# The row of column numbers for the marks: fp32 in PSUM in place of fp16 in SBUF

**Trace summary.** The page is one execution under the profiler, slowest core; times in us unless marked ns, Lnnn a source line. Parts: engine busy times, 40 slices in busy tenths (PEclk is TensorE's granted clock), DMA queues, the critical chain, the costliest instruction groups (busy, mean ns, idle before and its releaser), DMA issues. The chain is left out here.

```text
span 6718.9 us, 171421 instructions
## 1 busy us (share of the span) xinstructions
PE 5202.3 (77%) x50340; PEld 4007.4 (60%) x50340; DVE 4366.8 (65%) x14512; ACT 2158.6 (32%) x7206; POOL 4367.0 (65%) x4479
## 2 busy tenths in 40 slices
PE   5788899978788688888888888866764677388686
PEld 3677777755555355655556666546763677277475
DVE  7888888888899556666666665445434543555555
ACT  2333444444454133334445553232211221100100
POOL 0677777777777077777777777727752775077374
PEclk9999999677788599999999998878886888699798
DMA  2555555666666234344444554337882788288585
GB/s 69 150 152 154 160 168 173 184 196 199 208 226 222 66 104 107 107 107 119 119 128 142 157 159 112 76 105 264 308 325 98 270 302 319 85 317 284 179 302 158
DMA packets 491056, 1189.12 MB, mean 177 GB/s; under 512 B 224848, under 2 KB 259022, under 8 KB 461780
## 3 DMA queue, kind: packets, MB, share of 16 engines
q1 hardware_dynamic: 282778, 678.93, 29.3%
q0 software_dynamic: 167936, 262.17, 17.0%
q10 hardware_dynamic: 40032, 244.07, 9.3%
HBM read 916.33 MB, written 265.18 MB: 176 GB/s over the span
## 5 line engine op out<-in xcount | busy, mean ns | idle before, releaser
L578 POOL DMA_INDIRECT node_arrays<-tab,gather_ids x3920 | 3814.6, 973 | 1426.1 <-issue 1139.6
L1000 PE MATMUL bank<-node_arrays 128*128 128x147 bf16 (+5 forms) x3528 | 705.0, 376 | 257.6 <-ACT node_arrays L952 253.0
L1843 PE MATMUL bank<-node_arrays 128*64 128x72 f32 (+3 forms) x13720 | 683.8, 267 | 110.4 <-DMA node_arrays<-inc 110.4
L1531 PEld LDWEIGHTS bank<-identity,node_arrays 128*80 128x80 f32 x3136 | 391.1, 162 | 582.1 <-DMA node_arrays<-tab,gather_ids 503.0
L1843 PEld LDWEIGHTS bank<-node_arrays 128*64 128x64 f32 x13720 | 659.8, 160 | 117.0 <-DMA node_arrays<-inc 113.4
L1556 DVE TENSOR_SCALAR node_arrays<-node_arrays,window_node_ids 64x512 f32<-64x512 int32 x392 | 202.6, 517 | 777.2 <-PE bank L1531 422.7
L1013 PE MATMUL bank<-onehot,node_arrays 128*128 128x64 f32 x3136 | 663.0, 381 | 45.5 <-ACT onehot L966 40.8
L1531 PE MATMUL bank<-identity,node_arrays 128*80 128x128 f32 x3136 | 465.4, 296 | 267.9 <-DMA node_arrays<-tab,gather_ids 266.9
L1000 PEld LDWEIGHTS bank<-node_arrays 128*128 128x128 bf16 x3528 | 411.0, 132 | 435.3 <-ACT node_arrays L952 248.3
L1013 PEld LDWEIGHTS bank<-onehot,node_arrays 128*128 128x128 f32 x3136 | 596.5, 284 | 92.8 <-ACT onehot L966 59.0
L1036 DVE SCALAR_TENSOR_TENSOR node_arrays<-bank,near_tile_columns 128x384 bf16<-128x384 f32 x1176 | 648.4, 602 | 3.4
(11 more groups left out here) (274 smaller groups left out, 8109.1 us busy)
## 6 DMA issues: line engine op xcount, KB each, us to landing
node_arrays<-inc SPq DMA_DIRECT2D x52, 2352.0 KB
node_arrays<-inc SPq DMA_DIRECT2D x60, 1764.0 KB
node_arrays<-in_dst_rows SPq DMA_DIRECT2D x784, 128.0 KB
node_arrays<-tab,gather_ids POOLq DMA_INDIRECT x3936
inc<-node_arrays ACTq DMA_DIRECT2D x36, 1176.0 KB
node_arrays<-inc SPq DMA_DIRECT2D x28, 1400.0 KB
node_arrays<-inc SPq DMA_DIRECT2D x28, 1344.0 KB
node_arrays<-inc SPq DMA_DIRECT2D x12, 2940.0 KB
```

What stands on the lines that cost most here:

```text
L578: nc.gpsimd.indirect_dma_start(rows[:, u * J + j, :], None, table, bass.IndirectOffsetOnAxis(ap=m.idx[:, u, j:j + 1], axis=0)).then_inc(ga ...
L1000: last = nc.tensor.matmul(build_banks[j][:, 0:g.stretch.width], scaled[g.b][:, j, k, :], mark[:, g.b, j, 0:g.stretch.width], start=(k == 0 ...
L1531: last = nc.tensor.matmul(z[:, j * P:(j + 1) * P], rows[:, g.u * J + j, :], m.ident[:], start=False, stop=(j == J - 1))
L1843: last = nc.tensor.matmul(out, buf.table[:, t, :], inc[:, :, t, :], start=(t < 2), stop=(t >= NT - 2))
```

**Timings so far.**

| | us |
|---|---|
| median of 3 runs | 6719.29 (6716.19 to 6729.53) |
| the profiled execution | 6720.69, span 6718.9 |

**Computes.**

```python
phases = jnp.tanh(x @ pw1 + pb1) @ pw2 + pb2
ef = jnp.concatenate([x[tgt], x[src]], axis=-1)
k = jax.nn.sigmoid(jax.nn.relu(ef @ cw1 + cb1) @ cw2 + cb2)
msg = k * jnp.sin(phases[src] - phases[tgt])
agg = jax.ops.segment_sum(msg, tgt, num_segments=num_nodes)
```

**Patch.** The row in PSUM that the scaled one-hots are compared with is lengthened from 128 to 392 columns, and the marks are compared with it, where they were compared with an fp16 row in SBUF. The mark itself stays bf16 in SBUF.

```diff
-    ids = m.ps[6][:, 0:P]
+    row = m.ps[6][:, 0:WEIGHTED_WIDEST]
+    ids = row[:, 0:P]
...
-            nc.vector.tensor_copy(ids, m.iota[:, 0:P]).then_inc(ids_set, 1)
+            nc.vector.tensor_copy(row, m.iota16[:, 0:WEIGHTED_WIDEST]).then_inc(ids_set, 1)
...
-                        last = nc.vector.tensor_scalar(mark[:, g.b, j, 0:s.width], m.iota16[:, 0:s.width],
+                        last = nc.vector.tensor_scalar(mark[:, g.b, j, 0:s.width], row[:, 0:s.width],
                                                        combo[:, j:j + 1], None, ALU.is_equal)
```

**Forecast.** GpSimd's gathers were taken to set the pace early, VectorE from halfway through. Losses of 0, 2, 24 and 34 us sum to 60 us, less a few if gathers shorten: 6775 us predicted, 6735 to 6820.

**After the run.** Slower: a run takes 0.58% more time than it did.

The changed kernel takes 6760.55 us, the median of 8 runs (6734.84 to 6788.77), against 6717.74 us of the kernel before (8 runs). The ratio is 1.0058, with a 95% interval of 1.004 to 1.0077: 0.6% slower, 43 us.

What follows compares the result with a forecast made beforehand.

Steps and rivals of the forecast that it cites:

- VectorE and GpSimd run neck and neck: In the loop: GpSimd's gathers take 5.06 to 5.23 us a group; VectorE has 0.66, 0.55 and 0.51 us left over.
- A mark becomes as long as the other fp32 reads from PSUM: Three marks a group: each lasts 365 ns at 147 columns, 621 at 392, from a tensor_scalar's 1.04 ns a column.
- The first 176 groups lose nothing: Groups of 147 and 196 columns: GpSimd keeps setting the pace, so no time is lost.
- The 48 groups of 245 columns lose 2 us: Groups of 245 columns: about 0.05 us lost in each, 2 us in all.
- The 96 groups of 294 and 343 columns lose 24 us: Groups of 294 and 343 columns: about 0.25 us lost in each, 24 us in all.
- The 72 groups of 392 columns lose 34 us: Last groups, 392 columns: VectorE needs 5.60 us plus 0.1 us waits; 0.47 us lost in each, 34 us in all.
- A gain of a few microseconds from shorter gathers: GpSimd's gathers in the loop: if they shorten, a few us come off the 60 us sum.
- The strongest way to the other side: Loop: fast SBUF reads hinder gathers, PSUM reads cost less; 0.06 us a group, near 6696 us; chance of faster 0.07.
- the terms of the wide steps: Groups of 294 and 343 columns, claimed to lose 24 us, and of 392 columns, claimed to lose 34 us.

**Why the prediction was right.**

The main cause: a compare that read fp16 from SBUF at 0.26 ns a column reads fp32 from PSUM at 1.03 ns a column. Three marks a group then cost VectorE 0.32 us more at 147 columns and 0.85 us more at 392, in a loop where it had about half a microsecond a group to spare. Where the growth is larger than that, VectorE takes over the pace from GpSimd's gathers. With an unused sum of the same length put on VectorE instead, and the marks left as they were, the kernel took 6757.65 us, 1.0053 times the kernel before (the change: 6760.55 us, 1.0058 times); with the change in place and 0.4 us of other VectorE work cut from each group, it took 6706.51 us, 0.9984 times.

- *VectorE and GpSimd run neck and neck, VectorE with 0.5 to 0.7 us a group to spare.* Right. VectorE spent 213 us more on the marks (485.9 us for 272.7) and lost 160 us of idle time before its addition of the gathered rows; the loop ended 44 us later.
- *A mark becomes as long as the other fp32 reads from PSUM: 365 ns at 147 columns, 621 at 392.* Right: 356 and 609 ns. With the row in PSUM as fp16 a mark of 392 columns took 405 ns and the kernel 0.9997 of the time before; with the row in SBUF as fp32 a mark took 413 ns. So it is four bytes and PSUM together that make it 609 ns. The Trainium skill says in "VectorE: DVE Perf Modes", section "Why PSUM operands drop a tier", that a PSUM operand allows two elements per cycle at most, and one for fp32; the traces agree in the ratio of the two, with 0.51 ns a column for fp16 and 1.03 ns for fp32.
- *The first 176 groups lose nothing.* Right within what the trace can tell: -2.0 us in the 112 groups of 147 columns and +2.1 us in the 64 of 196, each known to 2 or 3 us. With fp32 in PSUM in these groups alone the kernel took 0.9999 of the time before (0.9976 to 1.0022), with 61 us more of VectorE work.
- *The 48 groups of 245 columns lose 2 us.* Measured 2.3 us, which cannot be told from no loss at all.
- *The 96 groups of 294 and 343 columns lose 24 us.* Measured 16.9 us; this term was sized too large. After the change these groups took 5.30 us each and not the 5.33 us expected, which is some 3 us. The rest is what they took before, where I had put 5.08 us for both widths: those of 294 columns did take that, those of 343 took 5.22 us (5.15 us if the first mark of a width is taken as the border), so less was there to lose.
- *The 72 groups of 392 columns lose 34 us.* Measured 25.8 us; this term was sized too large. I expected 5.60 us of VectorE work and 5.70 us in all for each group. From 1,850 to 2,150 us VectorE was busy for 293.88 us, and at 5.53 us a group that is 54.2 groups of 5.42 us. The wait inside its chain was 0.11 us, as allowed (0.1). The work before the change was less than I had it: 4.66 us a group and not 4.72. The trace lacks a few records, so the count of gathers gave too few groups; the same count made a group's length before 5.23 us where the starts of the marks give 5.17, and the two errors cancel in the loss. What does not cancel is that the marks grew by 0.85 us and not 0.88, and that the other instructions got shorter by some 0.1 us, most of all the compare of the target rows, 501 ns for 543 in that stretch. Why they got shorter stays open.
- *A gain of a few microseconds from shorter gathers.* The gathers did get shorter, 956 ns and not 969. That is 20 us over 1,568 gathers, but in the late groups the gathers no longer set the pace, so little of it is seen.

The sum was 60 us, the point 56 us above the kernel before, and 43 us were measured: the mechanism was right, and the terms of the wide steps were too large by 15 us.

The strongest way to the other side, that a kernel gains when VectorE's fast reads from SBUF no longer get in the way of the gathers, rested on a real effect that was too small here. With the row as fp32 in SBUF a mark of 392 columns took 413 ns, 8 ns more than from fp16 in PSUM, but a gather took 985 ns instead of 962, and the kernel was slower than the one before by 0.36% (0.16 to 0.56%); with fp16 in PSUM it was not (-0.03%). The Trainium skill, "SBUF — State Buffer", section "Who interferes with whom", says that VectorE in a mode that uses two ports, and GpSimd, shut each other out for a whole instruction. The trace agrees that gathers get longer, though the mean does not show how long one of them was held; the 23 ns of the mean, times 1,568 gathers, give 36 us, and the two loops end 35.6 us apart.

**What to carry to other kernels.**

Price an operand's move by its new rate per column, from a row of the same kind and operands (type and place together), and set the growth per turn against the engine's slack in that turn, step by step: of 213 us added here only 44 were paid, nearly all of them in the steps whose growth passed the slack. Take the length of a turn from the starts of one instruction and not from counts of records. Where GpSimd issues gathers beside VectorE, the choice of VectorE's form and operand matters beyond its own time: a fast form from SBUF, or one with two SBUF inputs, can lengthen the gathers (985 and 1046 ns on average here), and the same data as two bytes in PSUM didn't (962 ns, for 969 before).

**What the runs showed of the hardware.**

- A two-tensor instruction with both inputs in SBUF holds up an indirect gather that starts during it or just before it. Three of them in a row (1.69 us) made a gather that started 0.10 us ahead of them last 2.61 us in place of 0.95, one that started among them 1.89 us, and left one alone that had started 0.64 us before. With all marks made in this form, the mean gather rose from 969 to 1046 ns, 121 us over 1,568 gathers, and the kernel lost 155 us. The same kind of instruction with one input in PSUM did nothing of the kind: a gather that started 0.22 us into three of them took 0.95 us. Nor did marks from fp32 in PSUM (956 ns), and a tensor_reduce from SBUF of 882 ns did little (974 ns a gather, while the fast marks stayed in place).
- A compare of two-byte numbers in PSUM takes 0.51 ns a column, as long as of four-byte numbers from SBUF (0.52 ns). Two bytes in SBUF take 0.26 ns and four bytes in PSUM 1.03 ns.
- The granted TensorE clock reads 1.00 (2.4 GHz) from 196 to 640 us in the kernel before and 0.50 (1.2 GHz) in the kernel with fp16 in PSUM, and the matmuls' busy time there is the same (372.03 and 372.57 us), as is the number of gathers in it (351 and 351). What the records mean by it in this stretch stays open.
